# Mixture of experts in scaled fp16 pairs, with x kept in SBUF, stationary routed weights and scatters that add

### Which function is being tuned?

```python
x = x + attention(layernorm(x))             # 8 x 512 tokens of 128, 16 heads, causal, rope
xf = layernorm(x).reshape(-1, 128)          # 4096 tokens
geglu = lambda x, w1, w2, w3: gelu(x @ w1) * (x @ w2) @ w3     # 128 -> 512 -> 128
idx = argmax(xf @ Wg)                       # one of 8 experts for each token
out = x + geglu(xf, w1s, w2s, w3s) + geglu(xf, W1[idx], W2[idx], W3[idx])
```

### What was edited?

- The mixture's operands become pairs of fp16 (high and low) where they were fp32r. Weights are scaled by a power of two, found at the end of attention from the sums of squares of the nine weight sets (`big_square`); scales are taken out again in gelu, in the product and in the copies of the result.
- x's pair is made from the transpose in PSUM during attention and kept in SBUF (`x_pair`); the round trip through DRAM and the split in the mixture are gone.
- In the routed stage the weights are stationary and the rows move, so inner values come out transposed; the four transposes of each tile go.
- The shared result goes to the output itself, and the scatters add to it; gathers and VectorE's two adds go.
- Weights of the shared expert are loaded, scaled and split like the others, in a ring of three.

```diff
 def xt2_copy(b, at):
     nc.scalar.copy(xt2[:, :], ps_m[:, bank, :]).then_inc(xt2d, 1)
+    if b > 0:
+        nc.scalar.copy(x_pair[:, b - 1, 0, :], ps_m[:, bank, :]).then_inc(x2h, 1)
...
+def big_square(i):
+    act.wait_ge(in_big[i % 3], 16 * (i // 3) + 16)
+    nc.scalar.activation(k_half[...].bitcast(BF16)[:, 0:3 * INTER], big_raw[i % 3],
+                         ACT.Square, accum_out=big[:, i:i + 1]).then_inc(bigd, 1)
...
+def x2_low(b, bank):
+    nc.vector.tensor_tensor(x_pair[:, b - 1, 1, :], ps_m[:, bank, :], x_pair[:, b - 1, 0, :], ALU.subtract)
...
 normalise(NG * BATCH - 1, 1)
+dve.wait_ge(big_norm, 1)
+nc.vector.tensor_reduce(big_one[:, :], ps_s[:, 0, 0:EXPERTS + 1], AX_X, ALU.max).then_inc(biggest, 1)
+scales(2, big_one[:, :], biggest, big_scaling, 40)
+... five small operations that write factors[:, 0:5]
 for c in range(2):
     ot_low(NG * BATCH, c, end_chunk(c))
...
-    we = sb("we", [P, 2, E, WALL], F32R)
+    we = sb("we", [P, 2, E, WALL], F16)
...
 # GpSimd
+w_low(0)
+w_low(1)
 pool.wait_ge(slotted, 2)
 for b in range(BATCH):
     for t in range(QT * b, QT * (b + 1)):
         nc.gpsimd.indirect_dma_start(out=routed, ...)
-    (six subtractions of 256 columns for expert b)
+    if b + 2 <= E:
+        w_low(b + 2)     # six subtractions of 256 columns
...
-gather(k, v); scatter(k, v)
+for j in range(RTILES):
+    pool.wait_ge(ra, j + 1)
+    nc.gpsimd.indirect_dma_start(out=out, ..., in_=res[:, v, :], ..., compute_op=ALU.add)
...
 # ScalarE
-nc.scalar.copy(we_hi[...], w_raw[:, v, :]).then_inc(whi, 1)
+nc.scalar.activation(w_raw[:, i % 3, :], w_raw[:, i % 3, :], ACT.Copy, scale=w_up).then_inc(wscaled, 1)
+act.wait_ge(wscaled, i + 1)
+nc.scalar.copy(ws_hi if i == 0 else we_hi[:, i - 1, :], w_raw[:, i % 3, :]).then_inc(whi, 1)
...
-x_high(k + v, 1 - v)      # and x_low on VectorE
...
 # TensorE, routed tiles
-last = split3(ps_h[:, v % 2, w, :], rxt_hi[:, v % 2, :], rxt_lo[:, v % 2, :],
-              weights(we_hi, e, w * INTER, INTER), weights(we_lo, e, w * INTER, INTER), True, True)
+for c in range(CHUNK):
+    first = w * INTER + c * P
+    last = split3(ps_h[:, j % 2, w, c * P:(c + 1) * P], weights(we_hi, e, first, P), weights(we_lo, e, first, P),
+                  rxt_hi[:, j % 2, :], rxt_lo[:, j % 2, :], c == 0, c == CHUNK - 1, True)
...
-last = nc.tensor.transpose(ps_t[:, c * P:(c + 1) * P], hid[:, v % 2, c * P:(c + 1) * P], ident[:, :])
...
+last = split3(ps_y[:, j % 2, 0:EMB], ht_hi[:, j % 2, cols], ht_lo[:, j % 2, cols],
+              weights(we_hi, e, first, EMB), weights(we_lo, e, first, EMB), c == 0, c == CHUNK - 1)
...
 # ScalarE, routed tiles
+def rows_out(j):
+    act.wait_ge(ry, j + 3)
+    if j >= RING:
+        act.wait_ge(outd[v], 16 * (j // RING))
+    nc.scalar.activation(res[:, v, :], ps_y[:, j % 2, 0:EMB], ACT.Copy, scale=y_down).then_inc(ra, 1)
```

More of the change, by code:

```diff
@@ L45 @@
 ROPE_DOWN = 2.0 ** -16
+HID_UP = 2.0 ** -21
 SCORE_UP = DHEAD ** 0.5 * (X_UP * ROPE_DOWN) ** 2
@@ L170, in attention @@
     recip = sb("recip", [P, QT, GROUP], F32)
+    big_raw = [prod[:, 0, :, :, :].rearrange("p a h s -> p (a h s)")[:, 0:3 * INTER],
+               rope[:, 0, :, :, :].rearrange("p a h s -> p (a h s)")[:, 0:3 * INTER],
+               halves[0][:, :, :, :].rearrange("p a k s -> p (a k s)").bitcast(F32)[:, 0:3 * INTER]]
+    big = sb("big", [P, EXPERTS + 1], F32)
+    big_one = sb("big_one", [P, 1], F32)
     o_sb = sb("o_sb", [P, QT, GW], F32)
@@ L201, in attention @@
         xn2_saved = sem("xn2_saved")
-        xt2_saved = sem("xt2_saved")
         ln2_rstd = sem("ln2_rstd")
         xt2d = sem("xt2d")
+        x2h = sem("x2h")
+        x2l = sem("x2l")
+        in_big = [sem(f"in_big{i}") for i in range(3)]
+        bigd = sem("bigd")
+        biggest = sem("biggest")
+        big_norm = sem("big_norm")
+        big_scaling = sem("big_scaling")
+        factored = sem("factored")
         lgd = sem("lgd")
@@ L303, in xn2_slot, with big_load @@
                 return bass.AP(tensor=full.tensor, offset=sp.snap(b * (QT * ROW)), ap=[list(a) for a in full.ap])
+            def big_load(i):
+                if i >= 3:
+                    sp.wait_ge(bigd, i - 2)
+                sp.dma_start(big_raw[i % 3], w_shared if i == 0 else w_experts[i - 1]).then_inc(in_big[i % 3], 16)
             def batch(b, last):
                 for hg in range(NG - 1 if last else NG):
+                    if last and hg == 2:
+                        sp.wait_ge(rlo, 2 * NG * BATCH - 1)
+                        for h in range(GROUP):
+                            sp.wait_ge(stacked[h], 64 * (NG * BATCH - 1))
+                        for i in range(3):
+                            big_load(i)
                     for h in range(GROUP):
@@ L310, in batch @@
                         save_xn2(b)
+                for i in range(3, EXPERTS + 1 if last else 0):
+                    big_load(i)
             sp.sem_inc(xn2_saved, 16)
-            sp.sem_inc(xt2_saved, 16)
             for h in range(GROUP):
@@ L562, in batch @@
                             xt_high(b + 1, chunk_at(b, hg, LNT, last))
+                        i = (STEPS * (hg - 2) + t - 5) // 2
+                        if last and t % 2 and 0 <= i <= EXPERTS:
+                            big_square(i)
             xt_high(0, first_chunk(0))
@@ L763, in batch @@
                                 ln_stats(b, b, stats2, mv2, ln2)
+                        if hg == 2 and b > 0 and t == SLOT_OF[LN2] + 1:
+                            x2_low(b, chunk_at(b, hg, LN2, last)[1])
                         if hg == 2 and t == SLOT_OF[LG]:
@@ L1055, in _ @@
                 batch(b, b == BATCH - 1)
+            pe.wait_ge(bigd, EXPERTS + 1)
+            pe.wait_ge(maxed, BSTEPS * BATCH)
+            nc.tensor.matmul(ps_s[:, 0, 0:EXPERTS + 1], ones_f[:, :], big[:, :], start=True, stop=True).then_inc(big_norm, 1)
             ends = NG * BATCH
@@ L1123, in mixture @@
     ps_y = ctx.enter_context(nc.psum_tensor("ps_y", [P, 2, 512], F32))
[L1125 to L1129, removed]
+    in_w = [sem(f"fin_w{i}") for i in range(3)]
+    wscaled = sem("fwscaled")
     whi = sem("whi")
@@ L1175, in _ @@
     def _(sp):
[L1176 to L1209, removed]
@@ L1211, in _, with load_w, store_base @@
-        for k in range(PAIRS):
-            pair(k, k == PAIRS - 1)
+        def load_w(i):
+            sp.dma_start(w_raw[:, i % 3, :], w_shared if i == 0 else w_experts[i - 1]).then_inc(in_w[i % 3], 16)
+        for i in range(3):
+            load_w(i)
+        def store_base(b):
+            dst, src = out[b * SEQ:(b + 1) * SEQ, :], x_res[:, (b + 1) * QT:(b + 2) * QT, :]
+            sp.wait_ge(sr, b + 3)
+            sp.dma_start(dst.rearrange("(t p) e -> p t e", p=P), src).then_inc(based, 16)
@@ L1214, in _ @@
+        for b in range(BATCH):
+            if b + 3 <= E:
+                sp.wait_ge(wlo, b + 1)
+                load_w(b + 3)
+            if b == BATCH - 1:
+                sp.wait_ge(spread, 16 * T)
+                for v in range(FIRST_ROWS):
+                    sp.dma_start(rows[:, v, :], routed[v * P:(v + 1) * P, :]).then_inc(rin[v], 16)
+            if b > 0:
+                store_base(b - 1)
+        store_base(BATCH - 1)
         for v in range(FIRST_ROWS, RING):
             sp.dma_start(rows[:, v, :], routed[v * P:(v + 1) * P, :]).then_inc(rin[v], 16)
[L1216 to L1224, removed]
+        for j in range(RING, RTILES):
+            v = j % RING
+            sp.wait_ge(outd[v], 16 * (j // RING))
+            sp.dma_start(rows[:, v, :], routed[j * P:(j + 1) * P, :]).then_inc(rin[v], 16)
         sp.wait_ge(based, 16 * BATCH)
@@ L1231, in _, with w_low @@
         nc.gpsimd.memset(yt[:, 1, :], 0.0).then_inc(zero, 1)
+        def w_low(i):
+            pool.wait_ge(whi, i + 1)
+            for first in range(0, WALL, PIECE):
+                part = slice(first, first + PIECE)
+                hi, lo = (ws_hi[:, part], ws_lo[:, part]) if i == 0 else (we_hi[:, i - 1, part], we_lo[:, i - 1, part])
+                ins = nc.gpsimd.tensor_tensor(lo, w_raw[:, i % 3, part], hi, ALU.subtract)
+            ins.then_inc(wlo, 1)
+        w_low(0)
+        w_low(1)
         pool.wait_ge(slotted, 2)
@@ L1237, in _ @@
                     in_=xn2[:, QT + t, :], in_offset=None).then_inc(spread, 16)
[L1238 to L1242, removed]
-        bound = pool.to_reg(TOKENS - 1)
[L1246 to L1255, removed]
+            if b + 2 <= E:
+                w_low(b + 2)
+        bound = pool.to_reg(TOKENS - 1)
+        pool.wait_ge(based, 16 * BATCH)
+        for j in range(RTILES):
+            v = j % RING
+            pool.wait_ge(ra, j + 1)
             nc.gpsimd.indirect_dma_start(
                 out=out, out_offset=bass.IndirectOffsetOnAxis(ap=rows[:, v, EMB:ROW].bitcast(U32), axis=0),
-                in_=res[:, v, :], in_offset=None, bounds_check=bound, oob_is_err=False).then_inc(outd[v], 16)
-        pool.wait_ge(sr, BATCH + 2)
```

(234 more changed lines are left out.)

139 lines of the change are left out of this document (58 added, 81 removed).

### Where does the old version spend its time?

How to read it: one execution, slowest core, us unless ns; L and a number is a source line. 1 busy time by engine, 2 the same in 40 slices (tenths; PEclk the granted TensorE clock), 3 DMA queues, 4 the chain that set the end, 5 groups by cost and what they waited for, 6 DMA issues and landing times. The chain is left out here.

```text
span 1015.8 us, 26057 instructions
## 1 busy us (share of the span) xinstructions
PE 894.7 (88%) x8765; PEld 669.6 (66%) x8765; DVE 792.3 (78%) x2120; ACT 762.2 (75%) x1997; POOL 770.4 (76%) x513
## 2 busy tenths in 40 slices
PE   3499999999999999999999999999955888599995
PEld 1376777666677776767676677776634666388884
DVE  4888888888888888888898888888756777466663
ACT  3499989989998999998998999998823555244442
POOL 3599889979988988998898899889103677456664
PEclk9599999999999999999999999999986899799998
DMA  7472333322243332234323233432303443212220
GB/s 263 98 130 64 96 87 79 92 68 65 68 107 88 75 84 64 66 78 106 88 65 84 64 81 82 104 72 64 85 28 128 125 125 114 61 46 62 68 62 7
DMA packets 71842, 86.18 MB, mean 85 GB/s; under 512 B 13184, under 2 KB 57222, under 8 KB 71456
## 3 DMA queue, kind: packets, MB, share of 16 engines
q1 hardware_dynamic: 68192, 78.19, 30.6%
q0 software_dynamic: 3520, 6.32, 2.1%
HBM read 20.98 MB, written 11.70 MB: 32 GB/s over the span
## 5 line engine op out<-in xcount | busy, mean ns | idle before, releaser
L509 ACT ACTIVATE probs<-masked,negmax 128x128 f32<-128x128 f32 (+3 forms) x512 | 290.5, 574 | 61.9 <-DVE negmax L684 59.4
L684 DVE CUSTOM_DVE_ANT_0 masked<-ps_s,causal,exp_down 128x128 f32<-128x128 f32 (+3 forms) x512 | 269.4, 545 | 46.1 <-PE ps_s L933 41.1
L692 DVE TENSOR_TENSOR pt_lo<-ps_pt,pt_hi 128x384 f16<-128x384 f32 (+1 forms) x384 | 230.2, 600 | 59.0 <-ACT pt_hi L518 55.0
L942 PE MATMUL ps_pt<-ident,probs 128*128 128x128 f32 x1280 | 218.1, 285 | 5.0 <-ACT probs L509 3.1
L933 PE MATMUL ps_s<-stack 128*128 128x128 f16 (+3 forms) x1024 | 203.1, 301 | 10.9 <-DVE wo_lo L810 10.5
L956 PEld LDWEIGHTS ps_o<-v_parts,pt_hi 128*128 128x128 f16 x2560 | 146.8, 98 | 85.6 <-DVE pt_lo L692 28.0
L518 ACT CAST pt_hi<-ps_pt 128x384 f16<-128x384 f32 (+1 forms) x384 | 198.1, 516 | 0.9 <-PE ps_pt L942 0.9
L390 POOL TENSOR_TENSOR rot<-prod 128x1024 f32<-128x1024 f32 x62 | 147.3, 2376 | 55.2 <-issue 52.8
L956 PE MATMUL ps_o<-v_parts,pt_hi 128*128 128x64 f16 x2560 | 163.9, 193 | 10.6 <-DVE pt_lo L692 10.6
L375 POOL TENSOR_TENSOR prod<-k_half,rope 128x1024 f32<-128x1024 f32 x64 | 150.8, 2378 | 17.4 <-ACT k_half L482 17.4
L956 PE MATMUL ps_o<-v_parts,pt_lo 128*128 128x64 f16 x1280 | 152.4, 193 | 0.0
(11 more groups left out here) (193 smaller groups left out, 2035.7 us busy)
## 6 DMA issues: line engine op xcount, KB each, us to landing
stack<-halves SPq DMA_DIRECT2D x512, 96.0 KB, 2.2
w_raw<-w_experts_dram SPq DMA_DIRECT2D x8, 768.0 KB, 4.8
routed<-zero_row SPq DMA_DIRECT2D x1, 2515.5 KB, 18.2
rows<-routed SPq DMA_DIRECT2D x39, 64.5 KB, 1.8
xn<-xn_t SPq DMA_DIRECT2D x9, 256.0 KB, 2.7
xt_all<-xt SPq DMA_DIRECT2D x9, 256.0 KB, 2.7
rope<-rope_dram SPq DMA_DIRECT2D x1, 2048.0 KB, 10.2
xt_raw<-xt_all SPq DMA_DIRECT2D x8, 256.0 KB, 3.7
```

Source lines behind the costliest of these rows:

```text
L509: last = nc.scalar.activation(probs[u][:, cols], masked[u][:, cols], ACT.Exp, bias=negmax[:, par, i, h:h + 1], scale=-1.0, accum_out=rowsu ...
L684: last = nc.vector.tensor_tensor_reduce(out=masked[u][:, cols], in0=ps_s[:, j % 2, cols], in1=causal[:, SEQ - P * (i + 1):], scale=exp_dow ...
L692: nc.vector.tensor_tensor(pt_lo[u][:, :, :].rearrange("p k q -> p (k q)"), ps_pt[:, j % 2, 0:len(UNITS[u]) * P], pt_hi[u][:, :, :].rearran ...
L942: last = nc.tensor.transpose(ps_pt[:, j % 2, k * P:(k + 1) * P], probs[u][:, k * P:(k + 1) * P], ident[:, :])
```

### How fast was the old version?

| | |
|---|---|
| median of 3 runs | 1020.65 us (1016.08 to 1021.56) |
| profiled execution | 1017.63 us, span 1015.8 us |
| busy over the span | PE 88%, DVE 78%, ACT 75%, POOL 76% |
| 40 to 740 us (attention) | PE 669.56 of 700 us, ACT 632.36, granted clock 0.99 |
| 800 to 880 us (shared expert) | PE 63.70 of 80 us, DVE 55.38, POOL 51.80, clock 0.88 |
| 905 to 960 us (routed tiles) | PE 53.59 of 55 us, DVE 37.52, POOL 38.09, clock 1.00 |

### Did it help?

Slower: a run takes 5.0% more time than it did.

The changed kernel takes 1069.66 us (median of 4 runs, 1069.13 to 1070.56) where the kernel before, in the same comparison, takes 1018.53 us: a ratio of 1.0501, interval 1.0465 to 1.0538. It is 51 us slower.

A forecast was written before the change was run, and what follows sets the result against it. The prediction took TensorE to bound the routed stage and the chain through ScalarE and VectorE the shared stage. Routed -21, shared -8 and added work +12 gave -17 us: 1003 us, range 984 to 1018.

The forecast's parts named there:

- the pace of a routed tile, taken from attention: Routed stage: from attention's 0.029 us per 64-column matmul, 0.058 us at 128 columns, about 2.25 us a tile with the transpose.
- 39 tiles at 2.4 us: Routed stage: a tile falls from 2.84 to 2.4 us, so 39 tiles save about 21 us.
- scatters that last 156 us in place of 122: Routed stage, strongest way to a slower kernel: adding scatters take 4 us each in sequence, kernel about 1045 us; slower 0.08.
- its other terms: Outside the routed stage: 8 us off the shared stage, 12 us added for squares, end of attention and shared weights.
- 2.4 us a tile for ScalarE, VectorE and their waits: Routed stage: ScalarE 1.8 us and VectorE 1.7 us per tile plus some wait on GpSimd, taken as 2.4 us.
- A slower kernel: Whole kernel: chance 0.08, against 0.84 for faster and 0.08 for within half a per cent.
- Eight us were expected off: Shared stage: the ordinary 1.4 us split of x per batch goes, against a second weight pass of 1.47 us per expert.
- 4 us added ahead of it: Before the first shared matmul: weights' scaling, cast and six GpSimd pieces of 0.84 us add 4 us beyond the router.
- The stall of 4.6 us in every second batch: Shared stage: the stall in splitting x beside GpSimd's four scatters was expected to stay, in another instruction.
- 3 for nine squares: Last batch of attention: nine squares of about 1.5 us on ScalarE add 3 us.
- 5 at the end: End of attention: the scale's chain of small VectorE operations and the last halves of x add 5 us.
- the forecast's range: Whole kernel: 984 to 1018 us, around a predicted 1003 us.

### Why was the prediction wrong?

**The main cause: TensorE's instruction stream, not its array, sets the pace of the routed tiles.** The weights of a tile's expert have an address that TensorE works out, by register steps in its instruction stream, from a number loaded at run time. With 36 short matmuls a tile in place of long ones, the 24 address steps that the program has for a tile, and the load, no longer hide behind the array's work. With the expert of each tile fixed when the program is built (rows then pass through fixed experts and not their own), and all else as in the changed kernel, it takes 992.8 us in place of 1069.7: these 77 us are more than the whole loss of 51 us, and without them the change would have gained 26 us. A tile takes 4.10 us in the changed kernel and 2.26 us with fixed addresses.

**The step that failed: the pace of a routed tile, taken from attention.** In attention nine fp16 matmuls of 64 columns start within 0.26 us; from this the forecast estimated 0.058 us for a matmul of twice the columns, 2.1 us for a tile's 36 and 2.25 us with the transpose, and so 21 us saved. The array does just that: with fixed addresses matmuls start 0.056 us apart and a tile takes 2.12 us at its steadiest. What was overlooked is that attention's addresses are constants and the routed weights' are not; the forecast gave the load of the expert's number and the address steps no price. With address steps three matmuls took 0.25 us in place of 0.17 us, 1.0 us over a tile's 36, and a tile's start lost another 0.76 us (0.87 us between the transpose and the next matmul, 0.11 us with fixed addresses). So the tile took 4.10 us in the mean, and the routed stage, forecast to save 21 us, took 44.6 us more.

The trace of the kernel before held a sign of it. That kernel loads three experts' numbers in a row at every eighth tile, and there, between 890 and 1000 us, its TensorE waited four times for nothing that the profile shows, 2.8 us in all:

```profile
914.81 0.30 PE L1585 MATMUL ps_x<-ident,rows 128*128 128x128 f32 x1 [0.66 <-issue]
```

Two of the forecast's sums do not come out of its own numbers either. 39 tiles at 2.4 us in place of the 2.84 us that it read save 17 us and not 21 (22 us by the mean tile of 2.97 us). And scatters that last 156 us in place of 122 give, with its other terms, about 1059 us and not 1045.

The Trainium skill's page "TensorE: Matmul & The Clock Gate" offers, under "Back-to-back issue gap", another reading of 0.25 us for three: it gives about 81 ns as the sustained spacing of 128-column matmuls that each have a weight load. The run with fixed addresses does not bear it out: every matmul has its weight load and the spacing is 0.056 us, which is what the same page gives for matmuls back to back (55.6 ns, under "Wait — 56ns, not 53.3ns?").

**Load and address steps make each other worse.** With steps and no load the kernel took 1046.0 us in one run, 53 us over the fixed addresses; with the load and no steps 997.0 us in one run, 4 us over. Both together are 77 us, 20 more than the sum. Moving the load behind the hidden layer's 24 matmuls gave 1069.7 us, the same; its gap only moved in front of the projection. The kernel before loaded and stepped too, and hid most of it: in its timeline the hidden layer's matmuls, which used these addresses, had 512 columns and started 0.23 us apart, whether the program has a step in front of them or not.

```profile
923.91 0.40 PE L1517 MATMUL ps_h<-we,rxt_hi 128*128 x1
924.14 0.39 PE L1518 MATMUL ps_h<-we,rxt_lo 128*128 x1
924.38 0.40 PE L1516 MATMUL ps_h<-we,rxt_hi 128*128 x1
```

Its projection used such addresses as well, with 256 and 128 columns; whether steps cost time there isn't told apart.

**The other engines were costed well enough.** The forecast allowed 2.4 us a tile for ScalarE, VectorE and their waits; with fixed addresses they keep up with 2.26 us in the mean, ScalarE busy 49.1 and VectorE 45.0 of 60 us. The scatters that add, named as the strongest way to a slower kernel at 4 us each, took GpSimd 1.57 us each (1.02 us without adding) and were never what the stage waited for. A slower kernel was given a chance of 0.08; its cause was not foreseen.

**The shared stage came out better than forecast.** Eight us were expected off, with 4 us added ahead of it. From the load of the shared weights to VectorE's last addition it took 104.6 us in place of 119.4, 14.8 us less. The scaling, the cast and the six GpSimd pieces ahead of the first matmul did cost: it starts 11.7 us after the load in place of 9.2. But the matmuls of the third chunk, which before waited for a product that VectorE made behind the router's last operations, start 16.1 us after the load in place of 18.1, so at its start the stage is 2 us ahead and not 4 behind. The stall of 4.6 us in every second batch was expected to stay; four such stalls on the chain became two of 3.2 us.

**The cost in attention was mis-sized.** The forecast had 8 us: 3 for nine squares and 5 at the end, for the scale and the last halves of x. It was 24 us. The squares and the loads that feed them cost 12.4 us, near the full 13.5 us that the squares take on ScalarE, which in the kernel before was busy 22.8 of 25 us there (711 to 736 us): without squares and loads TensorE's wait for the exponentials fell from 8.2 to 1.6 us and the kernel took 1056.1 us. Making x's pair in the batches before was given no price at all; it cost 1.4 us in each batch (89.0 against 87.6 us), and left out in seven batches it gave back 8.5 us (1061.1 us). The end of attention was 3 us: 1.1 us of the scale's operations, and 1.7 us of matmuls at a granted clock of 0.50 (1.2 GHz) where it had been 1.00; the last halves of x lay off the path.

With fixed addresses the kernel's 992.8 us lie inside the forecast's range, but in part by errors that offset each other: the stretch ahead of the mixture was 25.7 us longer in that run (8 forecast), the shared stage 15 us shorter (4 in sum) and the routed stage 31 us shorter (21).

Left open: the runs change the address steps and the matmuls' use of a register address together, so which of the two takes the time isn't told apart; nor are the gaps of 0.2 to 0.3 us that now and then lie between two matmuls there.

### What carries over to other kernels?

A pace read off matmuls with constant addresses does not hold for matmuls whose operand is picked at run time. Before long matmuls are cut into short ones, count the register steps and loads that stand among them, and take the pace from matmuls of the same kind of address. A gap that the profile calls "issue", once in every tile, points at the instruction stream. And work added to an engine with little slack can be paid nearly in full: nine squares of 1.5 us on ScalarE, with their loads, cost 12.4 us.

### What did the runs show that was not expected?

- The load of one register for each tile cost about 4 us over 39 tiles (one run) where 0.056 us matmuls followed with fixed addresses, and 24 us where their addresses were worked out, whether it stood in front of the hidden layer or behind it.
- With the faster tiles, GpSimd's scatters, VectorE and ScalarE all kept up: between 900 and 960 us TensorE is busy nearly all the time with fixed addresses (columns: stretch, its length, busy us of PE, PEld, DVE, ACT and POOL with their counts, granted clock, DMA share, GB/s).

```profile
900.00:960.00 60.00, 59.25 (x1007) 58.92 (x1008) 45.00 (x84) 49.11 (x110) 40.52 (x26) 0.97 0.41 55
```

In the changed kernel, the same stretch:

```profile
900.00:960.00 60.00, 50.54 (x519) 38.94 (x519) 25.83 (x45) 25.22 (x60) 20.74 (x13) 0.93 0.21 28
```

- TensorE starts 1007 matmuls there against 519, at a granted clock of 0.97 and 0.93: "busy 50.5 of 60 us" hid a stream at half the pace.
- A scatter that adds takes 3.3 us from issue to landing (2.3 us without), and GpSimd 0.55 us more to issue.
